# A five-stage transformer program: three stages joined in one block, causal maxima masked on VectorE

### What is the reference?

```python
x = x + tanh(g_xattn[0]) * mha16(layernorm(x), ctx, ctx)           # stage A, 16 heads of 16
x = x + tanh(g_ffn[0])   * moe(layernorm(x), 16 experts, top 6)    # stage B, all experts computed, gates mostly 0
x = x + tanh(g_xattn[1]) * attention1(layernorm(x), ctx, ctx, mask)# stage C, one head of 256
h = layernorm(x)                                                   # stages D and E: a block of its own
scores = q @ k.T * scale                                           # D: 16 heads of 16, rotary positions
scores = where(causal, scores, -inf); attn = softmax(scores)       # D: causal
x1 = layernorm(h + out_proj(attn @ v))                             # D
x = x + tanh(g_ffn[1]) * layernorm(x1 + moe(x1, 8 experts, top 2)) # stage E
```

### Which lines change?

Stages A, B and C become generators: each engine's program yields at marked points. One block drives them, and at listed positions of stage A a step of B's preparation is taken, at listed positions of B one of C's. Only D and E keep blocks of their own, and no clearing stands between them. Tiles are placed by hand at fixed SBUF addresses in zones that a later stage reuses; PSUM is one tensor of eight banks, and the later stage waits on the former's semaphores before it writes a bank or reads `X`. The gates are loaded inside stage A.

In stage D the mask products of the maxima's direction go. VectorE now takes, for each of the two heads of a unit, an addition of a float32 mask and a reduction in one operation, which also writes the masked scores back to PSUM. The mask products of the transposed scores stay.

```diff
 def scores(G, u):                                   # tensor, stages A and D
     for e in range(2):
-        made = pe.matmul(s_ps[:, i % 2, e, 0:n], QS[...], KS[...], start=True, stop=not layer1)
-    if layer1:
-        for c in range(2):
-            for e in range(2):
-                made = pe.matmul(s_ps[:, i % 2, e, t * P + HALF * c:n], identh[rows(e, HALF), c, :],
-                                 mask_q[rows(e, HALF), c, HALF * c:P], start=False, stop=c == 1)
+        made = pe.matmul(s_ps[:, i % 2, e, 0:n], QS[...], KS[...], start=True, stop=True)
     made.then_inc(s_ready, 1)

 def maxima(G, u):                                   # vector
     dve.wait_ge(s_ready, i + 1)
+    if layer1:
+        for e in range(2):
+            at = STEPS * e + u
+            made = dve.tensor_tensor_reduce(s_ps[:, i % 2, e, 0:n], s_ps[:, i % 2, e, 0:n], mask_s[:, S - n:S],
+                                            -1.0, BIG, ALU.add, ALU.min, nm[:, G % 2, at:at + 1])
+        made.then_inc(max_done, 1)
+        return
     dve.tensor_reduce(nm[...][:, :, u], s_ps[:, i % 2, :, 0:n], axis=AX.X, op=ALU.max, negate=True).then_inc(max_done, 1)

 class Kit:
-    def release(self):
-        self.nc.clear_and_free_semaphores(self.sems)
-        self.nc.all_engine_barrier()
     def sb(self, name, shape, dtype=F32):
-        return self.stack.enter_context(self.nc.sbuf_tensor(f"{self.prefix}_{name}", shape, dtype))
+        tile = self.nc.alloc_sbuf_tensor_at(f"{self.prefix}_{name}", shape, dtype, offset=self.at)
+        self.at += -(-size // 32) * 32

 def flamingo_layers(nc, io, out):
-    mha_phase(nc, shared(0), "A", ...)
-    moe_phase(nc, shared(2), "B", ...)
-    xattn_phase(nc, shared(1), "C", ...)
+    with nc.Block() as block:
+        @block.sync
+        def _(sp):
+            run_out(a.sync(sp)); run_out(b.sync(sp)); run_out(c.sync(sp))
+        @block.tensor
+        def _(pe):
+            of_b, of_c = b.tensor(pe), c.tensor(pe)
+            for at in a.tensor(pe):
+                if at in ((30, 2), (30, 4), (31, 2)):
+                    next(of_b)
+            for at in of_b:
+                if at in [(NB - 1, u) for u in (8, 10, 12, 14, 16, 18, 20, 22)]:
+                    next(of_c)
+            run_out(of_c)
+        @block.vector
+        def _(dve):
+            of_b, of_c = b.vector(dve), c.vector(dve)
+            for at in a.vector(dve):
+                if at in ((27, 5), (28, 2), (28, 3), (28, 4), (28, 5), (28, 7), (29, 3), (29, 5), (29, 7),
+                          (30, 1), (30, 4), (30, 6), (31, 4), (31, 6)):
+                    next(of_b)
+            for at in of_b:
+                if at in [(NB - 1, u) for u in (0, 1, 2, 3, 4, 10, 12, 14, 16, 18, 20, 22, 24, 26, 28)]:
+                    next(of_c)
+            run_out(of_c)
+    ...
+    settled(a.sems + b.sems + c.sems + k.sems)      # clear semaphores, barrier; then D's block, E's block
```

More of the change, by code:

```diff
@@ L11 @@
 import itertools
-from contextlib import ExitStack
+import math
+from dataclasses import dataclass
+from typing import Callable
 F32 = mybir.dt.float32
@@ L72, in sem, with run_out @@
         return self.sems[-1]
+@dataclass
+class Stage:
+    sync: Callable
+    tensor: Callable
+    vector: Callable
+    scalar: Callable
+    gpsimd: Callable
+    sems: list
+    free: dict
+def run_out(program):
+    for _ in program:
+        pass
 def three_pass(pe, out, lhs, rhs, first=True, last=True):
@@ new lines, in unit, with width, work @@
+    def unit(u):
+        return pieces[u // NPAIR], u % NPAIR
+    def width(u):
+        return sum(n for _, _, n in unit(u)[0])
+    def work(G, step):
+        b, g = divmod(G, NG)
+        out = []
+        if step == M_STEP and G + 1 < GROUPS:
+            out.append(("m", G + 1, 0))
+        if step == OT_STEP and G:
+            out.append(("OT", G - 1, 0))
+        for i, at in enumerate(AV_STEP):
+            if at % STEPS == step and G >= at // STEPS:
+                out.append(("av", G - at // STEPS, i))
+        for n, i in task_at.get((g, step), ()):
+            if 0 <= b + AHEAD[n] < NB:
+                out.append((n, b + AHEAD[n], i))
+        return out
@@ new lines, in ring_order @@
+    def ring_order():
+        for n, b in FIRST:
+            for i in range(COUNT[n]):
+                yield (n, b), i, COUNT[n]
+        for n, b, i in AMID.values():
+            yield (n, b), i, COUNT[n]
+        yield ("m", 0), 0, 1
+        for G in range(GROUPS):
+            for step in range(STEPS):
+                if step in unit_at:
+                    for e in range(2):
+                        yield ("st", G, unit_at[step], e), 0, 1
+                for n, of, i in work(G, step):
+                    if n != "av":
+                        yield (n, of), i, COUNT[n]
+        for n, b in LAST:
+            for i in range(COUNT[n]):
+                yield (n, b), i, COUNT[n]
@@ new lines, in tensor, with fill, scores, scores_t @@
+    def tensor(pe):
+        def fill(key):
+            if before[key]:
+                taken(pe, before[key])
+            return ring[:, bank_of[key], :]
+        def scores(G, u):
+            b, g = divmod(G, NG)
+            pr, t = divmod(u, TB)
+            i = STEPS * G + u
+            n = P * (t + 1) if layer1 else S
+            if u == 0:
+                pe.wait_ge(stack_in[g // 2], 128 * (b + 1))
+            if i >= 2:
+                pe.wait_ge(max_done, i - 1)
+            for e in range(2):
+                made = pe.matmul(s_ps[:, i % 2, e, 0:n], QS[b % 2][rows(e, KS_ROWS), NPAIR * g + pr, t * P:(t + 1) * P],
+                                 KS[b % 2][rows(e, KS_ROWS), NPAIR * g + pr, 0:n], start=True, stop=True)
+            made.then_inc(s_ready, 1)
+        def scores_t(G, u):
+            b, g = divmod(G, NG)
+            part, pr = unit(u)
+            if u == 0:
+                pe.wait_ge(aug_in, 32 * (G + 1))
+            out = [fill(("st", G, u, e)) for e in range(2)]
+            for kc, at, n in part:
+                for e in range(2):
+                    made = pe.matmul(out[e][:, at:at + n], KS[b % 2][rows(e, KT_ROWS), NPAIR * g + pr, kc * P:(kc + 1) * P],
+                                     QS[b % 2][rows(e, KT_ROWS), NPAIR * g + pr, S - n:S], start=kc == part[0][0], stop=not layer1,
+                                     skip_group_check=True)
+                    if not layer1:
+                        made.then_inc(ring_ready, 1)
@@ new lines, in transposed @@
+        def transposed(name, b):
+            key = (name, b)
+            out = fill(key)
+            kind, i = name[:-1], int(name[-1])
+            if kind == "oT":
+                src = O
+                taken(pe, ("OT", NG * b + NG - 1))
+            elif layer1 and kind == "xT":
+                src = rope
+                pe.wait_ge(roped[0], b + 1)
+                pe.wait_ge(roped[1], b + 1)
+            else:
+                src = X[:, TB * b:TB * (b + 1), :] if layer1 else xn
+                pe.wait_ge(xn_ready, b + 1)
+            for t in range(TB):
+                made = pe.transpose(out[:, t * P:(t + 1) * P], src[:, t, i * P:(i + 1) * P], ident[:])
+            made.then_inc(ring_ready, 1)
@@ new lines, in bias_of_output, with run @@
+        def bias_of_output():
+            out = fill(("bo", 0))
+            pe.wait_ge(bo_ready, 1)
+            for c in range(KC):
+                made = pe.matmul(out[:, 0:D], bvw[:, c, :], w["o"][:, c, :], start=c == 0, stop=c == KC - 1)
+            made.then_inc(ring_ready, 1)
+        def run(name, of, piece):
+            if name == "m":
+                run_m(of)
+            elif name == "OT":
+                run_ot(of)
+            elif name == "av":
+                values(of, piece)
+            elif name == "bo":
+                bias_of_output()
+            elif name[1] == "T":
+                transposed(name, of)
+            else:
+                project(name, of, piece)
@@ new lines, in tensor @@
+        pe.wait_ge(w_in, 16 * len(names))
+        for name, b in FIRST:
+            for piece in range(COUNT[name]):
+                run(name, b, piece)
+        pe.wait_ge(consts, 1)
+        if layer1:
+            pe.wait_ge(mask_in, 32)
+        for u in range(STEPS):
+            scores(0, u)
+            if u in AMID:
+                run(*AMID[u])
+        for u in range(STEPS):
+            if u == 2:
+                run_m(0)
+            scores(1, u)
+        for G in range(GROUPS):
+            for step in range(STEPS):
+                if G + 2 < GROUPS:
+                    scores(G + 2, step)
+                if step in unit_at:
+                    scores_t(G, unit_at[step])
+                for name, of, piece in work(G, step):
+                    run(name, of, piece)
+                yield G, step
@@ new lines, in moe_phase, with m_base, slot, halves @@
+    x_last_in = k.sem("x_last_in")
+    y_stored = [k.sem(f"y_stored{i}") for i in range(2)]
+    if NP == 8:
```

(316 more changed lines are left out.)

2698 lines of the change are left out of this document (1214 added, 1484 removed).

### Where does the old version spend its time?

The page is one execution under the profiler, slowest core; times in us unless marked ns, Lnnn a source line. Parts: engine busy times, 40 slices in busy tenths (PEclk is TensorE's granted clock), DMA queues, the critical chain, the costliest instruction groups (busy, mean ns, idle before and its releaser), DMA issues. The chain is left out here.

```text
span 2105.5 us, 33325 instructions
## 1 busy us (share of the span) xinstructions
PE 1823.0 (87%) x11428; PEld 1151.0 (55%) x11428; DVE 1261.0 (60%) x2726; ACT 840.8 (40%) x1713; POOL 747.6 (36%) x960
## 2 busy tenths in 40 slices
PE   3899999998579999996788947999999988399996
PEld 1333333332168888885677833555555555277775
DVE  2777777777165655554677754555666563256665
ACT  1367766666422222222343321555554544122121
POOL 2223232321024343433222143444555331125556
PEclk8799999997679999998899975999999996589998
DMA  6534344540110000001011145334443240400000
GB/s 147 130 93 95 93 102 111 123 102 3 40 42 1 0 0 0 0 1 48 15 51 51 35 119 99 86 75 93 104 90 76 64 83 3 125 6 19 18 18 23
DMA packets 91373, 125.51 MB, mean 60 GB/s; under 512 B 13720, under 2 KB 45920, under 8 KB 91232
## 3 DMA queue, kind: packets, MB, share of 16 engines
q1 hardware_dynamic: 85088, 121.55, 24.4%
q0 software_dynamic: 6144, 2.12, 0.5%
HBM read 80.53 MB, written 42.99 MB: 59 GB/s over the span
## 5 line engine op out<-in xcount | busy, mean ns | idle before, releaser
L546 DVE TENSOR_REDUCE A_nm<-A_s 128x2 f32<-128x1024 f32 x256 | 310.0, 1224 | 146.7 <-PE A_s L357 146.5
L688 ACT ACTIVATE A_PT<-A_ring 128x512 f32<-128x512 f32 x512 | 278.0, 594 | 170.6 <-PE A_ring L374 167.7
L546 DVE TENSOR_REDUCE D_nm<-D_s 128x2 f32<-128x256 f32 (+3 forms) x256 | 208.5, 822 | 209.7 <-PE D_s L362 209.2
L688 ACT ACTIVATE D_PT<-D_ring 128x512 f32<-128x512 f32 (+1 forms) x384 | 181.1, 524 | 239.7 <-PE D_ring L382 238.2
L1408 POOL TENSOR_TENSOR B_acc_b<-B_acc_b,B_scaled 128x256 f32<-128x256 f32 x160 | 119.3, 746 | 115.4 <-ACT B_scaled L1352 108.0
L1264 DVE SCALAR_TENSOR_TENSOR all_X<-B_bank_d,B_gates,all_X 128x256 f32 (+1 forms) x160 | 77.0, 481 | 138.7 <-PE B_bank_d L82 136.8
L357 PEld LDWEIGHTS A_s<-A_KS,A_QS 48*128 48x128 f32 x512 | 50.9, 195 | 194.3 <-issue 148.7
L357 PE MATMUL A_s<-A_KS,A_QS 48*128 48x512 f32 x512 | 134.0, 520 | 22.9 <-DMA A_KS<-A_scratch_k 18.6
L398 PE MATMUL A_av<-A_PT,A_V 128*17 128x512 f32 x1024 | 143.9, 635 | 0.2 <-ACT A_PT L688 0.2
L374 PE MATMUL A_ring<-A_QS,A_KS 50*128 50x512 f32 x512 | 117.2, 449 | 27.9 <-ACT A_PT L688 18.1
L357 PE MATMUL D_s<-D_KS,D_QS 48*128 48x128 f32 (+3 forms) x512 | 113.8, 440 | 17.8 <-DMA D_KS<-D_scratch_k 16.1
(11 more groups left out here) (313 smaller groups left out, 4247.7 us busy)
## 6 DMA issues: line engine op xcount, KB each, us to landing
A_QS<-A_scratch_q SPq DMA_DIRECT2D x32, 256.0 KB, 3.9
A_KS<-A_scratch_k SPq DMA_DIRECT2D x32, 256.0 KB, 7.0
D_QS<-D_scratch_q SPq DMA_DIRECT2D x32, 256.0 KB, 4.0
D_KS<-D_scratch_k SPq DMA_DIRECT2D x32, 256.0 KB, 7.2
all_X<-in_x_dram SPq DMA_DIRECT2D x8, 512.0 KB, 7.9
A_c_t<-in_ctxT_dram SPq DMA_DIRECT2D x8, 512.0 KB, 9.0
A_scratch_q<-A_q_hi SPq DMA_DIRECT2D x16, 256.0 KB
A_scratch_q<-A_q_lo SPq DMA_DIRECT2D x16, 256.0 KB
```

The lines of the kernel that those rows point to most:

```text
L546: dve.tensor_reduce(nm[:, G % 2, :].rearrange("p (e u) -> p e u", e=2)[:, :, u], s_ps[:, i % 2, :, 0:n], axis=AX.X, op=ALU.max, negate=Tru ...
L688: act.activation(PT[:, 2 * u + e, 0:n], ring[:, bank_of[key], 0:n], ACT.Exp, scale=DH ** -0.5).then_inc(act_took, 1)
```

### How long did it take before?

| engine | busy us | share | instructions |
|---|---|---|---|
| TensorE (PE) | 1823.0 | 87% | 11428 |
| weight loads (PEld) | 1151.0 | 55% | 11428 |
| VectorE (DVE) | 1261.0 | 60% | 2726 |
| ScalarE (ACT) | 840.8 | 40% | 1713 |
| GpSimd (POOL) | 747.6 | 36% | 960 |

### What happened to the run time?

New time over old: 0.9699, so faster.

The changed kernel took 2037.97 us (median of four runs, 2028.94 to 2038.46) beside 2098.76 us for the kernel before: a ratio of 0.9699, with a 95% interval of 0.9656 to 0.9743. The forecast had been 2022 us.

A forecast was written before the change was run, and what follows sets the result against it. Waiting at the seams before B and C, with TensorE the bound inside B, and D's mask products were to shrink: 25 + 23 + 7 + 22 = 77 us off 2098.9, so 2022 us, between 1985 and 2062.

The forecast's parts named there:

- In front of B: Seam of A to B: about 32 us of waiting go, splits and router products enter A's tail; 25 us net gain.
- In front of C: Seam of B to C: some 30 us stand there, about 10 us of TensorE work return inside B; 23 us gain.
- The start and one clearing less: Start without its own block and one clearing of semaphores less: some 7 us gain, an estimate.
- D's term: Stage D: 1024 mask products go, half of up to 67 us real; VectorE's 60 us more mostly hides; net 22 us.
- The wait that the forecast had looked at: Stage D: TensorE waited for VectorE 62.2 us, VectorE far longer for TensorE, so most added VectorE work hides.
- The way to the other side: Stage D: reduction pair takes 2 us, VectorE becomes the bound, adds over 90 us; near 2115 us; slower given 0.04.

### Why was the prediction right in its direction and main terms, and too fast by 16 us?

**The main cause: weights, norms and first products of a stage run inside the stage ahead of it.** The kernel before took 2098.8 us. With A, B and C in one block but nothing prepared ahead, and the new mask, it took 2080.3 us; with the preparation 2038.0 us, so some 42 of the 61 us won are this (39 by a second measurement of the changed kernel, 2044.1 us beside 2102.6 us before). Joining as a whole, with the old mask kept, took 2099.4 us down to 2044.2 us. The terms below come to about 58 of the 61 us: 25 in front of B, 26 in front of C, 2 at the start and at one clearing, 5 in D.

**In front of B, 25 us net were forecast, and about that came.** From A's last value product to B's first expert product there stood 36.3 us before and 3.4 us after: 32.9 us less. Part was given back in A, as forecast. VectorE takes one reciprocal near the end of each of A's groups, 0 to 31. Those of groups 24 and 30 lie 87.9 us apart before and 96.2 us after, 8.3 us more; 32.9 - 8.3 = 24.6 us. The timeline of VectorE of the changed kernel shows the two ends:

```profile
458.69 0.25 DVE L590 RECIPROCAL A_rec<-banks 128x16 f32<-128x16 f32 x1
...
554.88 0.26 DVE L590 RECIPROCAL A_rec<-banks 128x16 f32<-128x16 f32 x1 [11.56 <-PE banks L495]
```

and of the kernel before:

```profile
464.29 0.25 DVE L561 RECIPROCAL A_rec<-A_ring 128x16 f32<-128x16 f32 x1
...
552.15 0.26 DVE L561 RECIPROCAL A_rec<-A_ring 128x16 f32<-128x16 f32 x1 [13.14 <-PE A_ring L475]
```

In the three profiles of kernels that prepare nothing ahead the distance was 87.7 to 88.2 us, in the five of kernels that do 95.8 to 99.9 us, so it is the preparation that costs it.

**In front of C, 23 us were forecast, about 26 came.** The seam to the first value product went from 54.2 to 20.8 us, 33.4 us less; B, in which TensorE is the bound, became 7.0 us longer by C's first products (10 were forecast). In the five profiles of kernels that prepare C in it, B took 388.1 to 388.3 us, in the three of those that do not 381.1 to 381.9. What is left of the seam is C's own ramp, by TensorE's timeline:

```profile
958.12 1.03 PE L1602 MATMUL banks<-all_ident,C_xn 128*128 128x128 f32 x8
960.77 0.66 PE L1630 MATMUL banks<-all_ident,C_PM 128*128 128x128 f32 x4 [1.62 <-ACT C_PM L1804]
964.92 0.76 PE L103 MATMUL banks<-C_c_hi,C_wk_hi 128*128 128x512 f32 x1 [3.49 <-POOL C_c_lo L1846]
```

TensorE waits for the first exponential and then 3.5 us for the low part of the next context, which GpSimd makes; after that wait a 512-column product took 0.63 us instead of 0.39 for some 5 us, since the clock had fallen behind the gap (granted 0.50 from 965.4 to 970.2 us, the lower of its two levels, 1.2 GHz).

**The start and one clearing less, 7 us forecast: about 2.** The first load was issued at 0.73 us instead of 5.15 us, but A's first score came only 1.4 us earlier (47.3 against 48.7 us), behind the trip of keys and queries through memory. The seam between D and E, where the clearing was left out, went from 57.0 to 56.1 us. Neither is clear of what varies: over all profiles the first score came at 45.3 to 48.8 us in the joined kernels and at 48.7 and 51.2 us with separate stages, and that seam took 55.9 to 59.9 us beside 56.3 and 57.0.

**The step that failed is the size of D's term: 22 us were forecast, about 5 came.** The forecast took the removed mask products as worth half of their 67 us of busy time, 33 us; its net of 22 us leaves 11 us for VectorE, which was to get 60 us more work and hide most of it. In the joined kernel, leaving out the products with the plain reduction kept gave 17.4 us (2044.2 to 2026.8 us), and the two-input reductions with the products kept cost 12.3 us (2044.2 to 2056.5 us). The mask's move alone in the kernel before gave 2097.9 us against 2102.6 us, within its uncertainty. So the price of the products was twice too high. VectorE's came out near the 11 us partly by luck: its busy time in D rose by 42 us (294.6 to 336.6) and not by 60, but more of it showed. The timeline of TensorE shows one reason for the products' price. In the kernel before:

```profile
1505.66 0.44 PE L357 MATMUL D_s<-D_KS,D_QS 48*128 48x384 f32 x2
1505.95 0.26 PE L362 MATMUL D_s<-D_mask_q,D_identh 64*128 64x128 bf16 x4
1506.04 0.42 PE L374 MATMUL D_ring<-D_QS,D_KS 50*128 50x384 f32 x2
```

and in the changed kernel:

```profile
1445.38 0.45 PE L382 MATMUL banks<-D_KS,D_QS 48*128 48x384 f32 x2
...
1445.66 0.34 PE L394 MATMUL banks<-D_QS,D_KS 50*128 50x384 f32 x2
```

Four products appear as 0.26 us of busy time, but the next product starts 0.09 us after the first of them. From the scores to the product behind the mask it is 0.38 us with the mask products and 0.28 without; over the stage the medians differ by 0.09 to 0.11 us for every width of the scores, where that product did not wait. 256 such groups at 0.1 us are some 25 us, an estimate of what the mask products keep from others. Not all of that is time: behind the narrowest scores (128 columns) the next product waited for something else in 28 of the 59 groups seen before, and then started 0.71 us after the scores; in the kernel with neither mask for the maxima it was 0.72 us.

Where VectorE's 12 us come back is to be read in TensorE's waits in D. With the old products kept on both sides, the two-input reductions are the only difference. In the joined kernel with the old mask, from 1258 to 1732 us:

```profile
PEld banks L382 <- DVE D_nm L573: 55.6, 73, 1.7
...
PE banks L494 <- DVE D_nm L582: 6.6, 15, 2.0
```

and with the two-input reductions beside the old products, from 1263 to 1747 us:

```profile
PEld banks L382 <- DVE D_nm L576: 51.5, 73, 1.7
...
PE banks L494 <- DVE D_nm L589: 17.1, 27, 2.1
```

The wait that the forecast had looked at, of the scores for the maxima (the first line of each), did not grow. The waits for VectorE's other work did: for the split of the finished maxima, which stands behind the reductions in VectorE's queue, from 6.6 to 17.1 us, and for the outputs (`D_O`) from 27.9 to 31.7 us. Together the three waits grew by 10 us. That they are the 12 us was read, not tested. The kernel before, from 1313 to 1794 us:

```profile
PEld D_s L357 <- DVE D_nm L546: 55.9, 72, 1.7
...
PE D_ring L374 <- DVE D_O L570: 14.9, 26, 1.5
PEld D_ring L374 <- DVE D_O L570: 12.4, 9, 1.7
...
PE D_ring L469 <- DVE D_nm L555: 7.7, 15, 2.0
```

and the changed one, from 1253 to 1725 us, show the same shift:

```profile
PEld banks L382 <- DVE D_nm L571: 47.3, 68, 1.7
...
PE banks L394 <- DVE D_O L601: 21.3, 26, 1.9
PE banks L489 <- DVE D_nm L584: 19.5, 20, 2.3
...
PEld banks L394 <- DVE D_O L601: 15.3, 10, 2.0
```

But between these two the products went as well: with no mask for the maxima and the plain reduction, the split's wait was already 13.0 us. So about half of its growth from 7.7 to 19.5 us goes with the missing products and not with the reductions.

**The way to the other side did not happen.** It had the two-input reductions at 2 us for a pair; they took 516 ns each on average, 1.03 us the pair, where 1.05 had been forecast. Each has a read of its accumulator of 142 ns besides, which overlaps with the next operation.

Why D gains only about 5 us although TensorE is busy for 38 us less (443 of 510 us, 482 of 521 before) stays open in part: VectorE is busy for 66% of it, and no run here removed the waits one by one.

### What carries over to other kernels?

A seam between stages is paid for mostly by its chain of load, split, norm and first product, and less by its barrier: here one block without barriers gave about 15 us at two seams, and moving the chain into the stage ahead another 40 us or so in the whole kernel. Book the give-back of each seam in the stage that takes the work: 8 us where engines took turns, 7 us where TensorE was full. Price a small matmul by the start of the next one and not by its busy time, and take even that as an upper bound: here 25 us by starts, 17 us when the products were left out. When work moves to another engine, look at the waits for everything that stands behind it in that engine's queue.

### What did the hardware show that was not expected?

The same instructions of stage A, in the five profiles of kernels that prepare B in it, took 513.5, 516.2, 519.1, 522.0 and 526.8 us from first score to last value product; the granted clock over that stretch was 0.92, 0.91, 0.91, 0.90 and 0.89. A whole stage thus varies by over 2% with the clock that is granted, and differences of 5 us in such a stage need several runs, not one profile.

A cast of 16 columns on VectorE in D, the first half of the maxima's split, took 174 ns at the least and 427 ns on average in the kernel before, up to 1.9 us. What makes it long is to be seen beside it, here in the changed kernel:

```profile
1440.54 1.29 POOL L793 TENSOR_TENSOR D_r<-all_X,D_cos 128x512 f32<-128x512 f32 x1
1440.58 1.28 DVE L582 CAST D_nm<-D_nm 128x16 fp32r<-128x16 f32 x1
```

The cast ends 0.03 us after GpSimd's operation. So it is throughout: of the 32 casts in D in the kernel before, the 20 with no tensor operation of GpSimd beside them took 0.17 or 0.18 us, and the 12 that began during one took 0.29 to 1.94 us and ended 0.02 to 0.03 us after it. In the changed kernel it is 20 and 12 again, the longest 1.76 us, and the 12 end 0.03 to 0.05 us after. By these ends the cast waits for GpSimd's operation; in the kernel before, the 32 casts take 8 us more than at the least time. The Trainium skill states that GpSimd shares its interfaces to SBUF with VectorE, and names as contending the VectorE instructions that run in a mode with two ports or have two inputs in SBUF (GPSIMD Engine Reference, "Specifications"). The cast has one input; in which mode it ran the trace does not show, and no run moved GpSimd's work away.
